# One more tile between maxima, no wait for the last maximum at a border, the maxima's parts and the norms moved to GpSimd and ScalarE, and head 0's buffers doubled

## The chip, the cores and the metric

The kernel runs on one core of a Trainium2 chip. The metric is the device time of one execution in microseconds (us). Five engines work side by side, each through its own list of instructions in order: TensorE (PE, its weight loads shown as PEld), VectorE (DVE), ScalarE (ACT), GpSimd (POOL) and SyncE (SP), which here only issues DMAs. They wait for each other by semaphores.

## The reference

Four sequences of 1024 tokens, 256 wide. The input is normalised by rows, and two branches are added to it: attention with 16 heads of 16 and a mixture of 8 experts.

```python
x = L0_attn_x                       # (4, 1024, 256)
xn = _layernorm(x, axis=-1)
x = x + attn(xn, ...) + ffn(xn, ...)

# attention: queries and keys are sums of a plain and a rotated projection
attn = jnp.einsum('bhqd,bhkd->bhqk', query, key) / scale
attn = jax.nn.softmax(attn, axis=-1)
out = jnp.einsum('bhqk,bhkd->bhqd', attn, value)
out = out @ Wo_w + Wo_b

# experts: each takes the k = 512 tokens with the highest gate score
scores = (jnp.tanh(xf @ gate_w.T) + 1.0) * 0.5
vals, idx = jax.lax.top_k(scores.T, k)
y = _layernorm(xf[flat_idx], ln_gamma, ln_beta)
h = jax.nn.gelu(einsum('knd,nfd->knf', y, fc1s) + b1s)
o = einsum('knf,ndf->knd', h, fc2s) + b2s
out = xf.at[flat_idx].add(o * kept_w[:, :, None])
```

## The kernel before

Every engine's program is written out by hand; the order of the code is the order of the work. There are three stages.

**Preparation (to about 145 us).** The input is normalised in 8 chunks of 512 tokens (`turn_xn` turns each on TensorE into PSUM banks 0 and 1, `copy_xnT` takes it out on ScalarE). Values, queries and keys are projected; queries and keys are split into three bf16 parts (`high_parts` on ScalarE, `remainders` on VectorE, `middle_parts` on ScalarE, `third_parts` on GpSimd) and stored by SyncE. Meanwhile VectorE finds each expert's threshold by 26 halvings (`probe_next`), then the indices. Head 0's projection has a path of its own (`rotate_head`, `head_high`, `head_rest`, `head_middle`, `head_low`, `store_h0`), used twice with the one pair of buffers `rot` and `parts_h0`. GpSimd gathers each expert's rows (`gather`), VectorE normalises them (`norm_rows`).

**Experts (about 145 to 392 us).** Eight experts of 512 rows, two matrix products each. Between their matmuls TensorE computes the scores from which VectorE takes the row maxima of the first group of attention (`first_max`, 32 of them, then `lead_uses`).

**Attention (from 392 us on).** There are 4 rows (sequences) of 4 groups of 4 heads, so 16 groups, counted here from 0 to 15; groups 0, 4, 8 and 12 are the first of a row. A group has 64 tiles (16 units of 4, a unit being `for p in range(PAIRS_G)`). For each tile TensorE computes 128 keys x 512 queries (`in_groups`, four matmuls on 32 columns each) into one of three PSUM banks used in rotation, and ScalarE takes the exponential (L802). A unit ends with four fp32 matmuls on the values (`values`, L1497). A softmax needs its row maxima ahead of the exponential, so while group n is worked on, the maxima of group n+1 are computed: TensorE makes a block of 128 queries x 1024 keys (8 matmuls, `side_use` "max") in a pair of banks (4 and 5, or 6 and 7), and VectorE reduces it to one column (`max_into`, L1028). 32 maxima make a group. Before a block may be written, the reduction two blocks back has to be done.

What the 32 slots of a group hold is given by `side_stream`; slots 2p and 2p+1 stand ahead of tiles 0 and 2 of unit p (`BEFORE_TILE = (0, 2)`). Each group does maxima 7 to 31 of the next group, then 0 to 6 of the one after (`AHEAD = 7`), and among them "neg": TensorE turns the 32 columns of maxima, VectorE splits them into three bf16 parts by four operations (L1042 to L1045), and SyncE puts these into the three spare rows of the next group's queries (`load_aug`), for which TensorE waits at the border of the groups (`aug_in`). With "neg" there are 33 uses for 32 slots, so one slot has two. Twice in a group "norm" turns half of the group's output (L1389), VectorE inverts its sums (L1055) and multiplies (L1056). In the first group of a row "turn" and "out" (L1393, L1424) compute the previous row's output product. The last group has no maxima.

## Time and profile before

| what | value |
|---|---|
| median of 3 runs | 1159.24 us (1157.92 to 1160.91) |
| the profiled execution, its time | 1158.73 us |
| its span in the trace | 1156.7 us |
| PE busy | 1115.6 us, 96% |
| PEld busy | 520.3 us, 45% |
| DVE busy | 817.9 us, 71% |
| ACT busy | 681.1 us, 59% |
| POOL busy | 191.8 us, 17% |

The span is the time from the first to the last instruction that the profiler saw; the profiled execution's own time holds 2 us more. Busy time of PE counts overlapping matmuls as one stretch, and a busy PE need not be one at its peak. Averages over the span mix the three stages, so the rows below are taken from single stretches.

### The profile page before, as it was taken

Reading aid. Unit: us, or ns where it says so; the run is one execution under the profiler, and the core shown is the slowest. Engines: PE = TensorE matmul, PEld = TensorE weight load, DVE = VectorE, ACT = ScalarE, POOL = GpSimd, SP = SyncE. Lnnn points to the kernel's source line nnn. Section 1 sums busy time; section 2 is a strip of 40 time slices with the busy share of each in tenths; the row PEclk is TensorE's granted clock in tenths of the full one; section 3 lists DMA queues with packets and bytes.
Section 4 is the critical chain, followed back from the end, with each engine's and each line's share of the span. In section 5 each row is a group of like instructions: output and inputs, shape, how many; then the busy total and the mean of one; then the engine's idle time right before and its main releaser. Section 6 shows DMA issues by size and latency. Waiting matters only on the chain.

```text
span 1156.7 us, 27142 instructions
## 1 busy us (share of the span) xinstructions
PE 1115.6 (96%) x11816; PEld 520.3 (45%) x11816; DVE 817.9 (71%) x1172; ACT 681.1 (59%) x1258; POOL 191.8 (17%) x146
## 2 busy tenths in 40 slices
PE   7999989999999999999999999999999999999998
PEld 6743456666666533333343333334333334433333
DVE  7489743444333888888887888888788888788802
ACT  4765431111111377777766777776677776577794
POOL 3623833444422200010000010000001000001000
PEclk8999999999999999999999999999999999999999
DMA  7844795778431102323122350330505303011001
GB/s 235 211 141 150 220 224 170 169 169 169 115 96 18 21 3 56 47 48 58 26 33 34 61 93 12 47 58 2 92 3 93 52 7 57 2 39 39 2 3 37
DMA packets 69223, 90.04 MB, mean 78 GB/s; under 512 B 9776, under 2 KB 52272, under 8 KB 69104
## 3 DMA queue, kind: packets, MB, share of 16 engines
q1 hardware_dynamic: 61728, 75.38, 29.3%
q0 software_dynamic: 7376, 12.92, 5.0%
q8 instruction: 93, 1.52, 0.6%
q14 instruction: 26, 0.21, 0.1%
HBM read 58.36 MB, written 29.52 MB: 76 GB/s over the span
## 4 chain that ended last, share of the span: by engine, by line
PE 83%; DVE 8%; DMA 2%; ACT 2%; POOL 2%; SPq 1%; issue 1%; ACTq 0%; DVEq 0%; POOLq 0%
PE PS L1368 36%; PE PS L1497 18%; PE PS L1474 8%; PE PS L1453 8%; DVE marks L1028 5%; PE PS L1256 2%; PE PS L1424 2%; PE PS L1389 2%; POOL arena L517 1%; PE PS L1238 1%; PE PS L1441 1%; DMA qk<-arena 1%; ACT expP L802 1%; PE PS L1159 1%; PE PS L1393 1%
## 5 line engine op out<-in xcount | busy, mean ns | idle before, releaser
L1028 DVE TENSOR_REDUCE marks<-PS 128x1 f32<-128x1024 f32 x512 | 604.5, 1219 | 157.5 <-PE PS L1441 87.9
L802 ACT ACTIVATE expP<-PS 128x512 f32<-128x512 f32 x1024 | 531.8, 604 | 222.0 <-PE PS L1368 221.8
L1368 PE MATMUL PS<-arena 96*32 96x512 bf16 (+1 forms) x4096 | 290.9, 380 | 9.3 <-DVE marks L1028 7.3
L1368 PE MATMUL PS<-qkbuf 99*32 99x512 bf16 (+1 forms) x3784 | 271.4, 380 | 7.1 <-DVE marks L1028 5.5
L1497 PE MATMUL PS<-expP,Vg 128*17 128x512 f32 x2048 | 264.6, 592 | 1.9 <-ACT arena L786 1.1
L1368 PEld LDWEIGHTS PS<-arena 96*32 96x32 bf16 (+1 forms) x4096 | 103.2, 95 | 209.4 <-issue 51.1
L1368 PEld LDWEIGHTS PS<-qkbuf 99*32 99x32 bf16 (+1 forms) x3784 | 94.9, 95 | 184.0 <-ACT expP L802 40.0
L775 ACT ACTIVATE arena<-PS,arena 128x512 f32<-128x512 f32 x64 | 43.8, 687 | 181.5 <-PE PS L1453 181.5
L1453 PE MATMUL PS<-arena,expP 128*128 128x512 f32 x256 | 119.5, 592 | 3.3 <-ACT arena L775 3.0
L1474 PE MATMUL PS<-expP,arena 128*128 128x256 f32 x512 | 114.9, 379 | 0.0
L555 POOL COPY Vg<-V 128x544 f32<-128x544 f32 x16 | 10.8, 714 | 607.0 <-PE PS L1497 607.0
L1474 PEld LDWEIGHTS PS<-expP,arena 128*128 128x128 f32 x512 | 96.6, 190 | 16.7 <-issue 2.8
L611 POOL DMA_INDIRECT acc<-arena,idx x32 | 50.4, 1574 | 146.0 <-DVE arena L1112 138.7
L1453 PEld LDWEIGHTS PS<-arena,expP 128*128 128x128 f32 x256 | 48.4, 190 | 52.7 <-issue 44.0
L1497 PEld LDWEIGHTS PS<-expP,Vg 128*17 128x17 f32 x2048 | 57.1, 97 | 32.0 <-ACT expP L802 5.4
L517 POOL TENSOR_TENSOR arena<-arena 128x1024 bf16<-128x1024 f32 x14 | 30.1, 2155 | 53.9 <-ACT arena L690 42.4
L1055 DVE RECIPROCAL arena<-PS 128x16 f32<-128x16 f32 x31 | 8.0, 258 | 36.7 <-PE PS L1389 36.7
L564 POOL DMA_INDIRECT arena<-table,idx x32 | 31.7, 991 | 12.6 <-issue 7.8
L1256 PE MATMUL PS<-w_v,arena 128*128 128x256 f32 x128 | 31.6, 396 | 0.0
L1238 PE MATMUL PS<-arena,w_q 128*128 128x512 f32 x64 | 30.4, 611 | 0.0
L684 ACT ACTIVATE arena<-PS,bias 128x512 bf16<-128x512 f32 x28 | 17.7, 682 | 21.3 <-PE PS L1238 13.3
L1238 PE MATMUL PS<-arena,w_k 128*128 128x512 f32 x64 | 29.7, 603 | 0.0
(187 smaller groups left out, 682.3 us busy)
## 6 DMA issues: line engine op xcount, KB each, us to landing
expP<-fc SPq DMA_DIRECT2D x16, 1024.0 KB, 7.4
qkbuf<-qk SPq DMA_DIRECT2D x96, 128.0 KB, 5.2
arena<-qk SPq DMA_DIRECT2D x96, 128.0 KB, 5.5
qk<-arena SPq DMA_DIRECT2D x14, 384.0 KB, 3.6
qk<-arena SPq DMA_DIRECT2D x14, 336.0 KB, 3.0
qkbuf<-x SPq DMA_DIRECT2D x8, 512.0 KB, 8.2
table<-qkbuf POOLq DMA_DIRECT2D x8, 512.0 KB, 7.5
acc<-expP SPq DMA_DIRECT2D x8, 512.0 KB, 3.1
```

The lines of the kernel that those rows point to most:

```text
L517: nc.gpsimd.tensor_tensor(out=parts_of(k)[:, :, 2, :], in0=rest[:, c % 2, o, :, :], in1=parts_of(k)[:, :, 1, :], op=ALU.subtract).then_inc ...
L564: nc.gpsimd.indirect_dma_start(got[:, cc, sl, :], None, table, bass.IndirectOffsetOnAxis(ap=idx[:, e, sl:sl + 1], axis=0)).then_inc(s[f"go ...
L611: nc.gpsimd.indirect_dma_start(acc, bass.IndirectOffsetOnAxis(ap=idx[:, e, sl:sl + 1], axis=0), res[:, cc, sl, :], None, compute_op=ALU.ad ...
L775: nc.scalar.activation(hT[:, f // 4, f % 4, :], PS[:, 2 + f % 2, :], ACT.Gelu_apprx_tanh, bias=b1_s[:, cc, f:f + 1]).then_inc(s["hT_done"], 1)
L802: nc.scalar.activation(expP[:, p % RING * PAIRS_KT + i // G4, i % G4, :], PS[:, score_bank(g, tile, last), :], ACT.Exp, scale=SCALE).then_ ...
L1028: return nc.vector.tensor_reduce(nmax[:, which, n], PS[:, bank:bank + 2, :].rearrange("p b k -> p (b k)"), AX.X, ALU.max, negate=True)
L1238: last = mm(PS[:, third_bank(k) + eo, :], (w_q, w_k)[o][:, kb, eo * P:(eo + 1) * P], xnT[:, kb, c * CH:(c + 1) * CH], start=kb == 0, stop= ...
L1256: last = mm(PS[:, third_bank(c) + t // 2, (t % 2) * D:(t % 2 + 1) * D], xnT[:, k, n * P:(n + 1) * P], w_v[:, k, :], start=k == 0, stop=k = ...
L1368: ins = mm(PS[part, bank, :], rows[:, at + part.start:at + part.stop], moving, start=True, stop=True)
L1453: last = mm(PS[:, 2 + f % 2, :], fc1_s[cc][:, k, f * P:(f + 1) * P], yT[:, k, :], start=k == 0, stop=k == KB - 1)
L1474: last = mm(PS[:, 4 + sl // 2, sl % 2 * D:(sl % 2 + 1) * D], hT[:, f // 4, f % 4, sl * P:(sl + 1) * P], fc2_s[cc][:, f, :], start=f == 0, ...
L1497: ins = mm(PS[LO * j:LO * j + VW, PVB, :], Vg[:, g % 2, kt, j, :], expP[:, p % RING * PAIRS_KT + i // G4, j, :], start=kt == 0, stop=kt == ...
```

## The change

- A slot now stands ahead of tiles 1 and 3 of its unit instead of 0 and 2. Ten maxima of a group are made two groups ahead instead of seven; a group has 32 maxima for its 32 slots, none has two.
- "neg" and the two "norm" leave this stream. They now take a turn in the rotation of the score banks (`ring_stream`: norm of the previous group's second half ahead of tile 14, norm of the first half ahead of tile 42, neg ahead of tile 50), and ScalarE copies them out between its exponentials (`ring_copy`).
- The maxima are split into three parts before they are turned, on GpSimd (`split_maxima`, four operations on 128 x 32), so three small bf16 matmuls turn them.
- For a norm VectorE only inverts the sums (`invert_sums`, three slots after the norm), GpSimd multiplies (`scale_sums`). GpSimd's order in a group is: copy of the values, both `scale_sums`, then `split_maxima`.
- The exponential's table is asked for right after the experts' last activation.
- Head 0's second half has buffers of its own; expert 0's rows are normalised by ScalarE (`first_rows`); GpSimd's second gather comes after its last part; the last `middle_parts` and `head_middle` come within expert 0. `turn_xn` alternates between two pairs of banks. `probe_next` uses constants in place of `step` and `nstep`.

```diff
 RING = 4 // PAIRS_KT
-BEFORE_TILE = (0, 2)
+BEFORE_TILE = (1, 3)
 MAXES = G4 * QT
-AHEAD = 7
+AHEAD = 10
 SCORES = (0, 1, 2)
...
 
-    seq = [] if last and g == NG - 1 else [("max", n, 1) for n in range(AHEAD, MAXES)] + [("neg",)]
+    seq = [] if last and g == NG - 1 else [("max", n, 1) for n in range(AHEAD, MAXES)]
     if not (last and g >= NG - 2):
-        seq = seq[:-1] + [("max", 0, 2), ("max", 1, 2)] + seq[-1:] + [("max", n, 2) for n in range(2, AHEAD)]
+        seq += [("max", n, 2) for n in range(AHEAD)]
+    assert len(seq) <= SLOTS
     extra = {}
-    if not (first and g == 0):
-        extra[6] = ("norm", 1)
-    extra[22] = ("norm", 0)
     if g == 0 and not first:
         extra |= {9: ("turn", 0), 13: ("out", 0), 18: ("turn", 1), 26: ("out", 1)}
     if last and g == NG - 1:
-        extra |= {10: ("turn early",), 20: ("norm", 0), 23: ("turn", 0), 26: ("out half", 0), 27: ("out half", 1), 29: ("out early",)}
-        del extra[22]
-    out = []
...
-    return out
+        extra |= {10: ("turn early",), 25: ("turn", 0), 27: ("out half", 0), 28: ("out half", 1), 30: ("out early",)}
+    return [([extra[slot]] if slot in extra else []) + seq[slot:slot + 1] for slot in range(SLOTS)]
+
+
+def ring_stream(n):
+
+
+    uses = {} if n == 0 else {7: ("norm", 2 * n - 1)}
+    if n == B * NG - 1:
+        return uses | {21: ("norm", 2 * n)}
+    return uses | {21: ("norm", 2 * n), 25: ("neg",)}
+
+
+def ring_start(n):
+
+    return 1 + sum(TILES + len(ring_stream(m)) for m in range(n))
+
+
+def ring_number(n, tile):
+    return ring_start(n) + tile + sum(2 * slot <= tile for slot in ring_stream(n))
+
+
+def ring_use(n, slot):
+
+    return ring_number(n, 2 * slot) - 1
+
+
+def ring_bank(r):
+
+    last = ring_start(B * NG - 1)
+    if r >= last:
+        return (6, 7, *(SCORES[(last + m + 2) % 3] for m in range(3)))[(r - last) % 5]
+    return SCORES[(r + 2) % 3]
 
...
-        lead_uses = [("max", 0, 2), ("max", 1, 2), ("neg",)] + [("max", n, 2) for n in range(2, AHEAD)]
+        lead_uses = [("max", n, 2) for n in range(AHEAD)]
...
-            def load_aug(g, count):
-
-                sp.wait_ge(s["side_done"], count)
+            def load_aug(g, number):
+
+                sp.wait_ge(s["exp_done"], number + 1)
...
+            def split_maxima(n, count):
+
+                pool.wait_ge(s["side_done"], count)
+                if n > 0:
+                    pool.wait_ge(s["exp_done"], 1 if n == 1 else ring_use(n - 2, 25) + 1)
+                m = nmax[:, n % 2, :]
+                chain(nc.gpsimd.tensor_copy(nsplit[:, 0, :], m))
+                chain(nc.gpsimd.tensor_tensor(out=nrest, in0=m, in1=nsplit[:, 0, :], op=ALU.subtract))
+                chain(nc.gpsimd.tensor_copy(nsplit[:, 1, :], nrest))
+                nc.gpsimd.tensor_tensor(out=nsplit[:, 2, :], in0=nrest, in1=nsplit[:, 1, :], op=ALU.subtract).then_inc(s["neg_split"], 1)
+
+            def scale_sums(number):
+
+                pool.wait_ge(s["inverse_done"], number + 1)
+                n, half = divmod(number, 2)
+                g = n % NG
+                o4 = turned_sums[:, half, :].rearrange("p (t h d) -> p t h d", t=4, h=G4)
+                dst = O[:, half * 4:half * 4 + 4, g * G4 * HD:(g + 1) * G4 * HD].rearrange("p t (h d) -> p t h d", h=G4)
+                nc.gpsimd.tensor_tensor(out=dst, in0=o4[:, :, :, 0:HD], in1=rsum[:, half, :, :].unsqueeze(3).broadcast_to([P, 4, G4, HD]),
+                                        op=ALU.mult).then_inc(s["norm_done"], 1)
...
             head_low(0)
-            gather(1)
             third_parts(13)
             head_rest(1)
             third_parts(14)
+            third_parts(15)
             head_low(1)
-            third_parts(15)
+            gather(1)
             for e in range(E):
...
+            def attend_row(b, first, last):
+                for g in range(NG):
+                    n = b * NG + g
+                    if 1 <= n < B * NG - 1:
+                        pool.wait_ge(s["pv_ready"], n * PAIRS_G)
+                        copy_values(*divmod(n + 1, NG))
+                    if g == 2:
                         add_bias(b + 1)
-
-            values_row(0, True)
-            for b in range(1, B):
-                values_row(b, False)
+                    for slot, u in ring_stream(n).items():
+                        if u[0] == "norm":
+                            scale_sums(u[1])
+                    if n < B * NG - 1:
+                        split_maxima(n + 1, side_base(b) + at_use(("max", MAXES - 1, 1), g, first, last))
...
-                if n > 0:
-                    act.wait_ge(s["h0_out"], 128)
-                nc.scalar.activation(parts_h0[:, 0, :], rot[:, 0, :], ACT.Copy).then_inc(s["h0_hi"], 1)
+                nc.scalar.activation(parts_h[n][:, 0, :], rots[n][:, 0, :], ACT.Copy).then_inc(s["h0_hi"], 1)
...
+            def first_rows():
+                act.wait_ge(s["row_shift_done"], 1)
+                for sl in range(4):
...
+                    if e == 0 and f == 2:
+                        middle_parts(THIRDS - 1)
+                        head_middle(1)
...
+            def ring_copy(u, r):
+
+                act.wait_ge(s["sc_ready"], r + 1)
+                if u[0] == "neg":
+                    nc.scalar.activation(nparts, PS[0:3 * MAXES, ring_bank(r), 0:P], ACT.Copy).then_inc(s["exp_done"], 1)
+                else:
+                    if u[1] >= 2:
+                        act.wait_ge(s["norm_done"], u[1] - 1)
+                    nc.scalar.activation(turned_sums[:, u[1] % 2, :], PS[:, ring_bank(r), :], ACT.Copy).then_inc(s["exp_done"], 1)
+
+            ring_copy(("neg",), 0)
+            nc.scalar.activation(spent[:, :], held[:, :], ACT.Exp)
...
-                chain(nc.vector.tensor_scalar(gain[:, :], PS[:, 2, 0:1], float(KEEP), step[:, :], ALU.is_ge, ALU.mult))
+                chain(nc.vector.tensor_scalar(gain[:, :], PS[:, 2, 0:1], float(KEEP), 0.5 ** (n - 1), ALU.is_ge, ALU.mult))
                 if n < BISECT:
-                    chain(nc.vector.tensor_scalar(cand[:, :], thr[:, :], gain[:, :], nstep[:, :], ALU.add, ALU.add))
+                    chain(nc.vector.tensor_scalar(cand[:, :], thr[:, :], gain[:, :], 0.5 ** n, ALU.add, ALU.add))
                     count_over()
-                nc.vector.tensor_scalar(thr[:, :], thr[:, :], gain[:, :], None, ALU.add)
-                nc.vector.tensor_scalar(step[:, :], step[:, :], 0.5, None, ALU.mult)
-                chain(nc.vector.tensor_scalar(nstep[:, :], nstep[:, :], 0.5, None, ALU.mult))
+                chain(nc.vector.tensor_scalar(thr[:, :], thr[:, :], gain[:, :], None, ALU.add))
...
-                    elif u[0] == "neg":
-
-                        m = PS[0:G4 * QT, bank, 0:P]
-                        chain(nc.vector.tensor_copy(nparts[:, 0, :], m))
...
-                    elif u[0] == "norm":
-
...
+            def invert_sums(number, ring):
+
+                dve.wait_ge(s["exp_done"], ring + 1)
+                if number >= 2:
+                    dve.wait_ge(s["norm_done"], number - 1)
+                half = number % 2
+                nc.vector.reciprocal(rsum[:, half, :, :], turned_sums[:, half, :].rearrange("p (t h d) -> p t h d", t=4, h=G4)[:, :, :, HD]).then_inc(s["inverse_done"], 1)
...
+                    n = b * NG + g
+                    for slot, uses_here in enumerate(side_stream(g, first, last)):
+                        if ring_stream(n).get(slot - 3, ("none",))[0] == "norm":
+                            invert_sums(ring_stream(n)[slot - 3][1], ring_use(n, slot - 3))
+                        run_side(uses_here, side_base(b) + ahead, lambda k: bank_in(g, first, last, ahead + k), g, row)
+                        ahead += len(uses_here)
...
-                if c >= 1:
-                    pe.wait_ge(s["xnT_done"], c)
+                if c == 1:
+                    pe.wait_ge(s["w_done"], 3)
+                elif c >= 2:
+                    pe.wait_ge(s["xnT_done"], c - 1 if c < 5 else c)
...
+            def ring_wait(r):
+                last = ring_start(B * NG - 1)
+                if r == last:
+                    pe.wait_ge(s["side_done"], side_base(B - 1) + before_group(NG - 1, False, True))
+                if r >= last + 2:
+                    pe.wait_ge(s["exp_done"], r - 4)
+                elif 3 <= r < last:
+                    pe.wait_ge(s["exp_done"], r - 2)
+
+            def ring_turn(u, r, n):
+                ring_wait(r)
+                if u[0] == "neg":
+                    pe.wait_ge(s["neg_split"], n + 2)
+                    for part in range(3):
+                        ins = mm(PS[MAXES * part:MAXES * (part + 1), ring_bank(r), 0:P], nsplit[:, part, :], ident_b[:, :], start=True, stop=True)
+                else:
+                    pe.wait_ge(s["pv_done"], u[1] + 1)
+                    for t in range(4):
+                        ins = nc.tensor.transpose(PS[:, ring_bank(r), t * P:(t + 1) * P], pvs[:, u[1] % 2, t * P:(t + 1) * P], ident)
+                ins.then_inc(s["sc_ready"], 1)
...
+                        if not more and sl == 1 and f == 6:
+                            pe.wait_ge(s["ident_done"], 1)
+                            ring_turn(("neg",), 0, -1)
...
-                                    source = {"neg": ("max", MAXES - 1, 1), "turn": ("norm", u[-1]), "out": ("turn", u[-1])}.get(u[0])
-                                    alone = flat[at] == source or first and k == 0 or last and g == NG - 1
+                                    source = {"out": ("turn", u[-1])}.get(u[0])
+                                    alone = source is not None and flat[at] == source or first and k == 0 or last and g == NG - 1
                                     side_use(u, use, bank_in(g, first, last, k), g, n, use if alone else use - 1)
...
-                            elif not (first and g == 0 and tile < 3):
-                                pe.wait_ge(s["exp_done"], number - 2)
-                            in_groups(score_bank(g, tile, last), qkb[g][0:AUG, 1, j, :], kt * P,
+                            if tile % 2 == 0 and tile // 2 in ring_stream(n):
+                                ring_turn(ring_stream(n)[tile // 2], ring_use(n, tile // 2), n)
+                            r = ring_number(n, tile)
+                            ring_wait(r)
+                            if first and g == 0 and tile == 0:
+                                pe.wait_ge(s["side_done"], LEAD)
+                            in_groups(ring_bank(r), qkb[g][0:AUG, 1, j, :], kt * P,
```

In the programs as built, `arena`, `qkbuf` and `marks` hold the operands, `PS` is PSUM, and the names in brackets are the semaphores waited for. TensorE before, in group 1, the unit in which neg is turned (L1368 on arena: a block for a maximum; on qkbuf: a score tile; L1385: neg; L1497: values):

```order
L1368 MATMUL PS<-arena 32x512 [waits side_done]
L1368 MATMUL PS<-arena 32x512 x7
L1368 MATMUL PS<-qkbuf 32x512 [waits exp_done]
L1368 MATMUL PS<-qkbuf 32x512 x3
L1368 MATMUL PS<-qkbuf 32x512 [waits exp_done]
L1368 MATMUL PS<-qkbuf 32x512 x3
L1385 MATMUL PS<-consts,marks 32x128 [waits side_done]
L1368 MATMUL PS<-qkbuf 32x512 [waits exp_done]
L1368 MATMUL PS<-qkbuf 32x512 x3
L1368 MATMUL PS<-qkbuf 32x512 [waits exp_done]
L1368 MATMUL PS<-qkbuf 32x512 x3
L1497 MATMUL PS<-expP,Vg 17x512 [waits exp_done]
```

TensorE now, the unit of tiles 48 to 51 of group 0 (L1458: blocks and tiles as above, L1436: neg):

```order
L1458 MATMUL PS<-qkbuf 32x512 [waits exp_done]
L1458 MATMUL PS<-qkbuf 32x512 x3
L1458 MATMUL PS<-arena 32x512 [waits side_done]
L1458 MATMUL PS<-arena 32x512 x7
L1458 MATMUL PS<-qkbuf 32x512 [waits exp_done]
L1458 MATMUL PS<-qkbuf 32x512 x3
L1436 MATMUL PS<-ident_b,arena 32x128 [waits neg_split,exp_done]
L1436 MATMUL PS<-ident_b,arena 32x128 x2
L1458 MATMUL PS<-qkbuf 32x512 [waits exp_done]
L1458 MATMUL PS<-qkbuf 32x512 x3
L1458 MATMUL PS<-arena 32x512 [waits side_done]
L1458 MATMUL PS<-arena 32x512 x7
```

The block moved behind the first tile and behind the third, and neg, which read the maxima themselves, now waits for GpSimd's parts with two tiles, a block and the values behind it.

VectorE before, across a border (L1028: a maximum, L1055 and L1056: norm, L1042: the start of neg's split):

```order
L1028 TENSOR_REDUCE marks<-PS 128x1 [waits side_ready] x11
L1055 RECIPROCAL arena<-PS 128x16 [waits side_ready]
L1056 TENSOR_TENSOR arena<-PS,arena 128x4x64 [waits dve_chain]
L1028 TENSOR_REDUCE marks<-PS 128x1 [waits side_ready] x16
L1055 RECIPROCAL arena<-PS 128x16 [waits side_ready]
L1056 TENSOR_TENSOR arena<-PS,arena 128x4x64 [waits dve_chain]
```

VectorE now, over the same kind of stretch (L1109: a maximum, L1193: `invert_sums`):

```order
L1193 RECIPROCAL arena<-arena 128x16 [waits norm_done,exp_done]
L1109 TENSOR_REDUCE marks<-PS 128x1 [waits side_ready] x18
L1193 RECIPROCAL arena<-arena 128x16 [waits norm_done,exp_done]
L1109 TENSOR_REDUCE marks<-PS 128x1 [waits side_ready] x14
L1193 RECIPROCAL arena<-arena 128x16 [waits norm_done,exp_done]
```

Only the inversions are left between the maxima; the second of a group stands ahead of the reduction of slot 24.

GpSimd now, the whole of one group and the start of the next (L581: copy of the values, L611: `scale_sums`, L599 to L602: `split_maxima`); before, only the copy stood there:

```order
L581 COPY Vg<-V 128x544 [waits pv_ready]
L611 TENSOR_TENSOR arena<-arena 128x4x64 [waits inverse_done] x2
L599 CAST arena<-marks 128x32 [waits exp_done,side_done]
L600 TENSOR_TENSOR arena<-marks,arena 128x32 [waits pool_chain]
L601 CAST arena<-arena 128x32 [waits pool_chain]
L602 TENSOR_TENSOR arena<-arena 128x32 [waits pool_chain]
L581 COPY Vg<-V 128x544 [waits pv_ready]
```

The split stands behind both multiplications of the group, and so behind the second inversion.

## Rows read from the trace of the kernel before

**Rows 1.** The page's chain that ended last, its shares by engine

```profile
PE 83%; DVE 8%; DMA 2%; ACT 2%; POOL 2%; SPq 1%; issue 1%; ACTq 0%; DVEq 0%; POOLq 0%
```

**Rows 2.** Timeline of PE over one unit of group 9: start, us, instruction

```profile
841.50 0.60 PE L1368 MATMUL PS<-arena 96*32 96x512 bf16 x8
841.94 0.61 PE L1368 MATMUL PS<-qkbuf 99*32 99x512 bf16 x8
843.32 1.03 PE L1497 MATMUL PS<-expP,Vg 128*17 128x512 f32 x8
844.18 0.60 PE L1368 MATMUL PS<-arena 96*32 96x512 bf16 x8
```

**Rows 3.** The other engines in that unit: start, us, idle before, releaser

```profile
842.16 2.35 DVE L1028 TENSOR_REDUCE marks<-PS 128x1 f32<-128x1024 f32 x2 [0.32 <-PE PS L1368]
842.44 2.06 ACT L802 ACTIVATE expP<-PS 128x512 f32<-128x512 f32 x4 [0.61 <-PE PS L1368]
843.09 0.10 PEld L1368 LDWEIGHTS PS<-qkbuf 99*32 99x32 bf16 x4 [0.39 <-ACT expP L802]
```

**Rows 4.** Timeline, a norm on PE and the block that follows it

```profile
854.91 0.66 PE L1389 MATMUL PS<-consts,arena 128*128 128x128 f32 x4
855.50 0.62 PE L1368 MATMUL PS<-arena 96*32 96x512 bf16 x8
```

**Rows 5.** Chain in order of time: three reductions in a row, at two successive borders

```profile
821.19 3.50 DVE marks L1028 x3
866.86 3.50 DVE marks L1028 x3
```

**Rows 6.** Timeline at the border that follows the last of these

```profile
868.14 0.61 PE L1368 MATMUL PS<-arena 96*32 96x512 bf16 x8 [0.46 <-DVE marks L1028]
870.50 1.99 PE L1368 MATMUL PS<-arena 96*32 96x512 bf16 x32 [0.45 <-DVE marks L1028]
```

**Rows 7.** Groups by form on POOL: count, busy, mean ns, idle before

```profile
L517 POOL TENSOR_TENSOR arena<-arena 128x1024 bf16<-128x1024 f32 x14 | 30.1, 2155 | 53.9 <-ACT arena L690 42.4 <-DVE expP L994 11.5
L548 POOL TENSOR_TENSOR rot<-rot,parts_h 128x512 f32<-128x512 f32 x2 | 2.3, 1158 | 3.3 <-ACT parts_h L749 3.3
L527 POOL CAST same_b<-consts 128x128 bf16<-128x128 f32 x1 | 0.3, 303 | 0.0
L587 POOL COPY arena<-arena 128x4 f32<-128x4 f32 x8 | 3.3, 415 | 0.2
```

**Rows 8.** A group by form on DVE, the inversion

```profile
L1055 DVE RECIPROCAL arena<-PS 128x16 f32<-128x16 f32 x31 | 8.0, 258 | 36.7 <-PE PS L1389 36.7
```

**Rows 9.** Timeline, POOL released by DVE, and POOL by itself

```profile
12.62 0.17 DVE L833 TENSOR_SCALAR ve<-mv 128x4 f32<-128x4 f32 x1
12.87 1.18 POOL L511 TENSOR_TENSOR rstd<-ve,minus_half 128x4 f32<-128x4 f32 x1 [1.12 <-DVE ve L833]
44.52 1.76 POOL L538 DMA_DIRECT2D table<-wtok  x1 [0.30 <-POOL wtok L535]
```

**Rows 10.** Timeline from the experts' end into group 0

```profile
389.57 1.23 DVE L1028 TENSOR_REDUCE marks<-PS 128x1 f32<-128x1024 f32 x1 [0.51 <-PE PS L1381]
392.49 1.05 PE L1368 MATMUL PS<-qkbuf 96*32 96x512 bf16 x16
398.00 1.92 PE L1368 MATMUL PS<-qkbuf 96*32 96x512 bf16 x32
```

**Rows 11.** Timeline of PE, the starts of groups 1, 14 and 15

```profile
437.55 0.61 PE L1368 MATMUL PS<-arena 96*32 96x512 bf16 x8 [0.45 <-DVE marks L1028]
1063.54 1.99 PE L1368 MATMUL PS<-arena 96*32 96x512 bf16 x32 [0.44 <-DVE marks L1028]
1107.07 1.04 PE L1368 MATMUL PS<-arena 99*32 99x512 bf16 x16
```

**Rows 12.** Timeline of PE, the start of expert 1

```profile
178.75 1.95 PE L1453 MATMUL PS<-arena,expP 128*128 128x512 f32 x4 [0.25 <-DMA arena<-b]
```

**Rows 13.** A group by form on DVE, one of the probes' operations

```profile
L913 DVE TENSOR_SCALAR step<-step 128x1 f32<-128x1 f32 x26 | 3.7, 143 | 0.0
```

143 lines of the change are left out of this document (57 added, 86 removed).

## The prediction

> **What bounds the kernel now.** I read the chain of waits first. Its shares by engine are the reader's first sight: TensorE carries 83% of the time [rows 1], so anything that only unloads another engine is worth what TensorE waits for it. Then the timeline of one unit of attention, which repeats some 240 times. A unit runs from 841.50 to 844.18: 2.67 us [rows 2]. A block for a maximum and a pair of tiles take 0.43 to 0.44 each (841.50 to 841.94), twice, and the values 0.86 (843.32 to 844.18). That adds up to 4 x 0.43 + 0.86 = 2.58. From 841.50 to 843.32 there are 1.82, not 1.73: 0.09 too many. The third view shows whose they are: the weights of the unit's last tile are loaded at 843.09, released by an exponential [rows 3]. The tile takes the bank of the unit's first tile, whose exponential began at 842.44 and frees it 0.65 later. VectorE's two reductions take 2.35 together and it idles 0.32, ScalarE's four exponentials 2.06 (some 0.5 apart) and it idles 0.61 [rows 3]. So TensorE works, with a slip of 0.09 a unit.
>
> A group takes 866.86 - 821.19 = 45.67 [rows 5]. 16 units of 2.67 are 42.72; the other 2.95 are two norms, each 0.59 of transposes (854.91 to 855.50) [rows 4], and the border. There three reductions stand in a row [rows 5]: TensorE has one block too many (0.43), waits 0.46 for VectorE ahead of it, and 0.45 ahead of the next group [rows 6]: 1.34. The small rest is waiting about the norms.
>
> **The change, part by part.**
>
> *The order within a unit.* Now it is tile, block, tile, tile, block, tile, values. With a unit's start as 0: the first tile starts at 0, its exponential 0.50 later (841.94 to 842.44 before), and its bank is free 0.65 after that, at 1.15. The last tile is due there at 1.49, 0.34 later: the slip goes. The third tile waits for the preceding unit's last exponential, done 0.6 ahead. Blocks are ready for VectorE 0.66 after their start (841.50 to 842.16): at 0.87 and 1.73. Reductions start at 0.87 and 2.00 (1.13 apart when they queue, 2.35 less one of 1.22 to 1.23, as in [rows 10]) and the second ends at 3.22. The block that needs its banks starts at 2.58 + 1.07 = 3.65, slack 0.4. Unit: 2.58, bounds 2.55 and 2.67 (nothing gained). I take 2.58, the sum of the rows.
>
> *Norms in the score rotation.* The four transposes stay, 0.59, without the wait about them: at a start of 0.85 in its unit the norm needs a bank whose exponential is long over. ScalarE's copy (0.5 more) fits in its 0.61 of idle time, and VectorE's inversion, 0.26 [rows 8], fits into its own 0.3. Bounds 0.55 and 0.75; I take 0.59.
>
> *neg.* Three matmuls of 128 columns: between 0.1 and 0.3, taken 0.15. But what it waits for is new. TensorE stands at neg 0.85 into unit 12 (tile, block, tile). neg needs GpSimd's split, and in GpSimd's list that stands behind the second multiplication, which needs the inversion, which VectorE does after the reduction of slot 23. Counted from the start of unit 12: the block of slot 22 started at 0.21 - 2.58 = -2.37, its reduction at -1.71; that of slot 23 starts 1.13 later at -0.58, the inversion 1.13 later at 0.55 (with the issue 0.58) and is done at 0.84. Already that is when TensorE arrives. GpSimd starts 0.08 after a VectorE result (12.79 to 12.87) [rows 9]: 0.92. Its two-input operation costs 1158 ns on 512 elements and 2155 on 1024 [rows 7], so 1.95 ns an element and 0.16 fixed: 0.66 for the 256 elements of the multiplication, and 0.72 with its broken pattern. The four of the split on 32 columns: 0.22 each by the same line (the cast on 128 took 303 ns [rows 7]), 0.88, with three waits of GpSimd for itself between them. The trace has one such wait, 0.30 ahead of a DMA [rows 9], and 0.08 from another engine; I take 0.1, the nearer in kind. Sum: 0.92 + 0.72 + 0.88 + 0.3 = 2.82, and TensorE a good 0.1 later: 2.95 against 0.85, a stall of 2.1. ScalarE and VectorE run dry in it, and TensorE, which is the bound, gets none of it back. Bounds: with operations near their fixed 0.16 each and no gaps, 1.0; with every two-input operation at the 1.18 of the small one in [rows 9], the copies at 415 ns [rows 7] and 0.3 a wait, 5.
>
> On such a hand-over the trace and a page look at the same thing. The Trainium skill (GPSIMD Engine Reference, Performance versus the Vector engine) has GpSimd's two-input addition at 4497 ns for 2048 elements and about half VectorE's rate, and its advice is to leave elementwise work on VectorE. The trace agrees: 1.95 ns an element here, 2.2 there; by the page's figure (an estimate) the multiplication takes 0.56, and the sum would be 2 us lower. Its advice speaks against this part, and the stall above is how it would show.
>
> *An ordinary group* is then 16 x 2.58 + 2 x 0.59 + 0.15 + 2.1 = 44.71, where it was 45.67: it saves 0.96. The border itself costs nothing now: 32 maxima for 32 slots, and neg's rows come 8 us ahead of it. The first groups of rows keep their turns and outputs, so they save the same. Groups 1 to 13: 13 x 0.96 = 12.5.
>
> *Group 0 loses.* The last of the lead maxima now stands ahead of the experts' very last matmul. Its reduction starts 0.2 before the stage's end and lasts till 1.0 after, and tile 0 waits for all ten. Only then does VectorE do the last expert's additions and scalings (1.33 a half), and the second block waits for these: reductions at 3.6 and 4.75, the blocks two further on at 4.85 and 6.0, unit 2 at 7.5. Before, it came 398.00 - 392.49 = 5.5 after the first block [rows 10], since the last lead reduction had begun at 389.57 [rows 10]. Loss 2.0. Three more lead maxima for one neg in the stage before: 3 x 0.43, 1.3. The rest of group 0, 437.55 - 398.00 = 39.55 [rows 10, 11], becomes 14 x 2.58 + 0.59 + 0.15 + 2.1 = 38.96: gains 0.6. Net loss 2.7 (bounds 0 and 4). The earlier table load is hidden in both, ScalarE idles there.
>
> *Group 14* has 22 blocks in 22 slots: 11 units of 2.58, 5 of some 2.2 (ScalarE's 2.06 [rows 3] and a hand-over), 2 x 0.59 and 0.15, and no stall, since no reduction is left ahead of the inversion: 40.7. Before 1107.07 - 1063.54 = 43.5 [rows 11]. Gain 2.8. *Group 15* has no blocks and ScalarE is about as loaded as TensorE; two more copies of 0.5 cost 1.0 (0 to 2).
>
> *Preparation.* Two of each probe's small operations (143 ns [rows 13], 0.06 apart) go and two scalar operands become constants: some 0.2 a probe, of 26, but the first 12 hide behind value matmuls and the others are soon bound by TensorE. With the turned chunks no longer waiting for each copy: 2 us. ScalarE no longer waits for head 0's store ahead of expert 0, which lets expert 0 start some 4 earlier, but expert 1 starts when its weights land: before, TensorE waited 0.25 for them [rows 12], so it was level with the DMA. That DMA is behind all stores of the parts. The second gather moves some 15 us back into the same crowd. I count 1 of the 4. Sum 3; bounds 0 (all hidden by DMA) and 7. Experts 1 to 7 stay as they are.
>
> **Sum** against the profiled execution's own 1158.73 (span 1156.7 and 2.0 around it; the median of the runs is 1159.24, 0.5 more): -12.5 + 2.7 - 2.8 + 1.0 - 3 = -14.6. 1144.1.
>
> **The rivals.**
>
> *A, slower: GpSimd's small operations are dear.* Place: the same wait at neg, 14 times (groups 0 to 13). If a two-input operation on 32 columns costs about what the small one in [rows 9] does (1.18) and a copy 0.415 [rows 7], the split takes 3.2 + 3 x 0.1, the multiplication stays 0.72: stall 0.92 + 0.72 + 3.5 + 0.1 - 0.85 = 4.4, price 14 x 2.3 = 32: 1176. It decides from a stall of 3.1 on, since 14.6 / 14 = 1.0 above mine. For it: that row, and the 0.30 of a self-wait. Against: that row is a power, and the straight line through the two plain ones leaves 0.16 fixed.
>
> *B, slower: the unit stays at 2.67.* If a block in the new order waits for VectorE by as much as the tile waited for ScalarE, 0.09 x 16 x 14 = 20 come back: 1164. For it: VectorE is busy for 2.35 of 2.58. Against: the slack of 0.4 above.
>
> *C, much faster: no wait at neg.* Slot 21 to slot 25 are 7 tiles, 4.5 us, which is enough for the reduction and the split alone. If GpSimd's split did not stand behind the second multiplication the stall would vanish: 14 x 2.1 = 29: 1115. Against: the order as built has it there.
>
> *D: the preparation's part is hidden whole* behind DMAs: 1147, on the forecast's side.
>
> **How the numbers follow.** Forecast with D 0.70, A 0.12, B 0.09, C 0.09. The forecast's own range is 1130 (stall 1.2) to 1157 (stall 3). To hold 8 in 10 it is widened up to B and the near part of A: 1127 to 1166. A change of 0.3% (3.5 us) is about what this measurement can tell from none. Faster by more: the forecast's cases but 0.05 of them, C, and 0.02 of B, together 0.76. Within 0.3%: 0.07, of the forecast 0.03, of B 0.03, of A 0.01. Slower: of A 0.11, of B 0.04, of the forecast 0.02, 0.17.
>
> **What would show it.** In the profile after: a unit of 2.58 in the timeline, with no weight load released by an exponential late in it; VectorE still idle for some 0.25 a unit; no three reductions in a row; one wait a group of TensorE on GpSimd's last split operation of 2.1 us, with the inversion, the multiplication and four small operations in line ahead of it, and none in group 14; groups of 44.7; unit 2 of group 0 7.5 after the experts' end; expert 1 3 us earlier and still released by its DMA. The prediction is wrong in its main term if the wait at neg is under 1 or over 3 us, in its second if units are not 2.58, and as a whole if attention from the experts' end to the last exponential changes by less than 5 us or gets longer.

## The result, and the profile after

The changed kernel takes 1155.66 us (median of 13 runs, 1150.92 to 1158.18), the kernel before 1158.27 (13 runs beside them): ratio 0.9971, 95% interval 0.9961 to 0.9981. The change wins 3 us and not 15. One of the thirteen runs of the kernel before took 1634.24 and is left out of the ratio, which is that of the means of the others. In the profiled executions the span goes from 1156.7 to 1152.8, and the account below is made between these two.

Where the 3.9 went, by stage. The first tile of a stretch ends the stage before it; the rows of before are [rows 10, 11].

| stage | before | after | change | predicted |
|---|---|---|---|---|
| start to unit 2 of group 0 | 398.00 | 399.71 | +1.71 | +0.3 |
| unit 2 to group 1 | 39.55 | 38.95 | -0.60 | -0.6 |
| groups 1 to 13 | 625.99 | 623.28 | -2.71 | -12.5 |
| group 14 | 43.53 | 41.70 | -1.83 | -2.8 |
| group 15 and the end | 49.63 | 49.16 | -0.47 | +1.0 |
| sum | | | -3.90 | -14.6 |

The timeline of TensorE in the profile after, at the starts of these stages (unit 2 of group 0, groups 1, 14 and 15; start, us, instruction):

```profile
399.71 1.91 PE L1458 MATMUL PS<-qkbuf 99*32 99x512 bf16 x32
...
438.66 0.43 PE L1458 MATMUL PS<-qkbuf 99*32 99x512 bf16 x4
...
1061.94 1.95 PE L1458 MATMUL PS<-arena 99*32 99x512 bf16 x32
...
1103.64 1.04 PE L1458 MATMUL PS<-arena 99*32 99x512 bf16 x16
```

Four of the five stages are within 1.5 of the forecast. Nearly all that is missing, 9.8, is missing in groups 1 to 13. The first rows are one unit there, the same of group 9 as in [rows 2, 3]:

```profile
841.22 0.39 PE L1458 MATMUL PS<-qkbuf 99*32 99x512 bf16 x4
...
841.87 0.61 PE L1458 MATMUL PS<-qkbuf 99*32 99x512 bf16 x8
...
842.74 0.39 PE L1458 MATMUL PS<-qkbuf 99*32 99x512 bf16 x4
842.96 1.04 PE L1586 MATMUL PS<-expP,Vg 128*17 128x512 f32 x8
843.82 0.40 PE L1458 MATMUL PS<-qkbuf 99*32 99x512 bf16 x4
```

The unit lasts 843.82 - 841.22 = 2.60, for 2.67 before and 2.58 forecast. From its start to the values it is 1.74 for four tiles and two blocks without a slip: the order works. At the border (871.48 in this profile, after group 9) unit follows unit at the same 2.60; the three reductions and the two waits of [rows 5, 6] are gone. Then neg, where the new wait was expected. The timeline of all engines there; the bracket is the idle time before, and what ended it:

```profile
858.08 0.24 DVE L1193 RECIPROCAL arena<-arena 128x16 f32<-128x16 f32 x1
858.18 0.39 PE L1458 MATMUL PS<-qkbuf 99*32 99x512 bf16 x4
858.40 0.62 POOL L611 TENSOR_TENSOR arena<-arena 128x256 f32<-128x256 f32 x1 [18.52 <-DVE arena L1193]
858.96 0.21 POOL L599 CAST arena<-marks 128x32 bf16<-128x32 f32 x1
859.25 0.25 POOL L600 TENSOR_TENSOR arena<-marks,arena 128x32 f32<-128x32 f32 x1
...
859.86 0.24 POOL L602 TENSOR_TENSOR arena<-arena 128x32 bf16<-128x32 f32 x1
860.25 0.24 PE L1436 MATMUL PS<-ident_b,arena 128*32 128x128 bf16 x3 [1.68 <-POOL arena L602]
...
861.15 1.79 PE L1586 MATMUL PS<-expP,Vg 128*17 128x512 f32 x8
...
862.64 0.72 PE L1458 MATMUL PS<-qkbuf 99*32 99x512 bf16 x4
```

Down to neg's start at 860.25 the order is the forecast one: inversion, multiplication, four small operations about 0.3 apart, and TensorE idle for 1.68. What was in no term of the sum is the lines behind it. The values that take 1.03 to 1.07 elsewhere take 1.79 here, a tile 0.72 and not 0.39. TensorE works at half speed. The profile's windows say so directly; the columns are the stretch, its length, the busy time of PE, PEld, DVE, ACT and POOL, the granted clock, the DMA share and GB/s:

```profile
860.00:861.00 1.00, 0.75 (x19) 0.56 (x23) 0.00 (x0) 0.48 (x2) 0.10 (x1) 1.00 0.00 0
861.00:862.00 1.00, 1.00 (x16) 0.43 (x12) 0.82 (x1) 0.94 (x2) 0.00 (x0) 0.68 0.01 1
862.00:863.00 1.00, 1.00 (x11) 0.27 (x6) 0.41 (x1) 0.00 (x0) 0.00 (x0) 0.50 0.10 15
863.00:864.00 1.00, 1.00 (x14) 0.55 (x10) 0.00 (x0) 0.53 (x1) 0.00 (x0) 0.50 0.05 8
864.00:865.00 1.00, 1.00 (x17) 0.55 (x13) 0.74 (x1) 0.38 (x2) 0.00 (x0) 0.62 0.00 0
865.00:866.00 1.00, 1.00 (x20) 0.56 (x16) 1.00 (x2) 1.00 (x3) 0.00 (x0) 1.00 0.00 0
```

The clock falls to 0.50 of full speed, its lower level of 1.2 GHz, about 1.1 after neg, and is back at 2.4 some 3.4 later. Half of 3.4 is lost: 1.7. The loss summed over the windows is 0.32 + 0.50 + 0.50 + 0.38 = 1.70. In this execution it happens behind four of the fourteen pauses at neg: groups 2, 5, 8 and 9. A window of 4 us over the first of the four:

```profile
519.00:523.00 4.00, 4.00 (x44) 1.88 (x44) 1.33 (x2) 2.02 (x4) 0.00 (x0) 0.63 0.05 8
```

Neg follows neg after 44.9 where no stretch lies between (906.81 to 951.75), and after 46.6 where one does (860.25 to 906.81). Before the change the granted clock stayed at full level through all of attention.

The Trainium skill (TensorE: Matmul & The Clock Gate, Terms) puts the penalty of time spent at a reduced clock at that time multiplied by one minus the ratio. By that rule a stretch of 3.4 at half rate costs 1.7, an estimate, and the trace agrees: 46.6 - 44.9.

The account of the missing 9.8 is then: four stretches, 6.8; an ordinary group of 44.90 and not 44.71, 13 x 0.19 = 2.5; each pair of a group with turns and its successor saves 101.71 - 100.70 = 1.0 where two ordinary groups save 2 x 0.77, three times 0.5 = 1.6. Against it stand 1.2 that the kernel before lost once, in group 7, waiting for one late exponential. Sum 9.7.

### The profile page after: what moved, and what is told of

Same layout as the page of the kernel before. It is cut to its first block, busy times and chain, and to the rows that moved or that the text cites. A ratio compares the mean times of both kernels' runs of the same rounds, so it can differ in the third digit from the quotient of the medians.

```text
span 1152.8 us, 27261 instructions
## 1 busy us (share of the span) xinstructions
PE 1099.7 (95%) x11830; PEld 571.1 (50%) x11830; DVE 782.3 (68%) x1020; ACT 725.0 (63%) x1310; POOL 224.3 (19%) x242
## 4 chain that ended last, share of the span: by engine, by line
PE 54%; issue 24%; DMA 6%; DVE 6%; POOL 5%; SPq 3%; ACT 2%; POOLq 0%; ACTq 0%; DVEq 0%
PE PS L1458 17%; PE PS L1586 9%; PE PS L1539 8%; PE PS L1563 8%; DMA arena<-acc 3%; PE PS L1325 2%; PE PS L1307 2%; SPq L450 2%; DVE marks L1109 2%; POOL arena L611 1%; ACT expP L882 1%; POOL arena L665 1%; DMA qk<-arena 1%; PE PS L1527 1%; PE PS L1510 1%
## 5 line engine op out<-in xcount | busy, mean ns | idle before, releaser
L1109 DVE TENSOR_REDUCE marks<-PS 128x1 f32<-128x1024 f32 x512 | 609.1, 1220 | 180.5 <-PE PS L1458 94.3
L882 ACT ACTIVATE expP<-PS 128x512 f32<-128x512 f32 x1024 | 558.2, 606 | 144.5 <-PE PS L1458 143.6
L1458 PE MATMUL PS<-arena 96*32 96x512 bf16 (+1 forms) x4096 | 310.3, 381 | 2.9 <-ACT expP L882 1.8
L1458 PE MATMUL PS<-qkbuf 99*32 99x512 bf16 (+1 forms) x3760 | 292.6, 381 | 3.4 <-DVE arena L1174 1.1
L1586 PE MATMUL PS<-expP,Vg 128*17 128x512 f32 x2048 | 271.2, 598 | 1.6 <-ACT arena L863 1.1
L1458 PEld LDWEIGHTS PS<-arena 96*32 96x32 bf16 (+1 forms) x4096 | 121.6, 96 | 165.2 <-issue 65.6
L1458 PEld LDWEIGHTS PS<-qkbuf 99*32 99x32 bf16 (+1 forms) x3760 | 111.1, 96 | 147.2 <-issue 59.3
L611 POOL TENSOR_TENSOR arena<-arena 128x256 f32<-128x256 f32 x31 | 19.3, 621 | 426.5 <-DVE arena L1193 426.5
L1586 PEld LDWEIGHTS PS<-expP,Vg 128*17 128x17 f32 x2048 | 62.4, 98 | 49.0 <-ACT expP L882 5.1
L581 POOL COPY Vg<-V 128x544 f32<-128x544 f32 x16 | 10.7, 708 | 196.0 <-PE PS L1586 196.0
```

The costliest lines, as they stand in the source:

```text
L611: nc.gpsimd.tensor_tensor(out=dst, in0=o4[:, :, :, 0:HD], in1=rsum[:, half, :, :].unsqueeze(3).broadcast_to([P, 4, G4, HD]), op=ALU.mult). ...
L882: nc.scalar.activation(expP[:, p % RING * PAIRS_KT + i // G4, i % G4, :], PS[:, ring_bank(r), :], ACT.Exp, scale=SCALE).then_inc(s["exp_do ...
L1109: return nc.vector.tensor_reduce(nmax[:, which, n], PS[:, bank:bank + 2, :].rearrange("p b k -> p (b k)"), AX.X, ALU.max, negate=True)
L1458: ins = mm(PS[part, bank, :], rows[:, at + part.start:at + part.stop], moving, start=True, stop=True)
L1586: ins = mm(PS[LO * j:LO * j + VW, PVB, :], Vg[:, g % 2, kt, j, :], expP[:, p % RING * PAIRS_KT + i // G4, j, :], start=kt == 0, stop=kt == ...
```

## The experiments

The theory: the pause at neg comes from the place of the split in GpSimd's list and from nothing else, and a pause of this length now and then brings TensorE's clock down. The rivals: the stretches belong to what stands at neg, or come from TensorE being busy nearly all the time; or another wait stands right behind the one that is seen.

### The split ahead of the multiplication

```diff
 for slot, u in ring_stream(n).items():
+    if u == ("norm", 2 * n) and n < B * NG - 1:
+        split_maxima(n + 1, side_base(b) + at_use(("max", MAXES - 1, 1), g, first, last))
     if u[0] == "norm":
         scale_sums(u[1])
-if n < B * NG - 1:
-    split_maxima(n + 1, side_base(b) + at_use(("max", MAXES - 1, 1), g, first, last))
```

> GpSimd's list alone is changed: the split of the maxima stands ahead of the group's second multiplication instead of behind it. My theory: the wait of TensorE at neg (1.68 idle and about 2.0 of delay, 14 times) comes from that place in the list alone, and the short stretches at the lower granted clock (3.4 us at 0.5, four in the profiled run of the changed kernel, each beginning about 1 us after a neg and costing 1.7) come from the pause. Both go: 1155.7 - 14 x 2.0 - 4 x 1.7 = 1121, mean granted clock 0.997, and runs closer together than 7 us. Rival 1, the clock falls for another reason (TensorE is busy nearly all the time): the pause goes, the stretches stay, 1128, mean clock 0.991 again. Rival 2, the next thing in line takes the place of the split (VectorE's last maximum): neg still waits 0.5 to 1, 1135.

Measured: 1129.96 (1128.63 to 1130.85), ratio to before 0.9744 (0.9725 to 0.9764). The timeline of group 9, GpSimd and neg:

```profile
839.74 0.21 POOL L599 CAST arena<-marks 128x32 bf16<-128x32 f32 x1 [16.42 <-DVE marks L1109]
840.63 0.24 POOL L602 TENSOR_TENSOR arena<-arena 128x32 bf16<-128x32 f32 x1
842.77 0.22 PE L1436 MATMUL PS<-ident_b,arena 128*32 128x128 bf16 x3
842.77 0.62 POOL L611 TENSOR_TENSOR arena<-arena 128x256 f32<-128x256 f32 x1 [1.90 <-DVE arena L1193]
```

The split is done 1.9 before neg wants it, and the multiplication, now behind it, is waited for by nobody. No wait takes the pause's place. From neg to neg it is 43.32 and not 44.90, so the pause was worth 1.58 a group, 22 in all. Attention is at full clock again, here as one window:

```profile
395.00:1125.00 730.00, 718.99 (x10272) 315.22 (x10271) 584.15 (x531) 587.29 (x1103) 66.15 (x113) 1.00 0.24 40
```

The stretches went with the pauses, so rival 1 is out, and with neg at once served, rival 2. By the rows that is 22 + 6.8 = 29 off the span of 1152.8, and 1124 would be left; the profiled span is 1129.0. Of the other 5, 2.9 are in the preparation: expert 1 starts at 178.38 and not 177.18, and a stretch of its own (1.7) follows, more on that below. Most of the rest are two losses that stand once each in this execution, 1.2 at a late exponential (TensorE idles 0.99 before 823.65) and 1.4 in the group from 842.77 to 887.56, where the profile shows no wait over 0.43. Both were read off the profile and not tested.

### A pause that is a little longer, and one that is shorter

The split's third operation done four times (the same values), behind the multiplication as in the changed kernel:

```diff
-chain(nc.gpsimd.tensor_copy(nsplit[:, 1, :], nrest))
+for again in range(1 if n == 0 else 4):
+    chain(nc.gpsimd.tensor_copy(nsplit[:, 1, :], nrest))
```

> The changed kernel with one of the split's four small operations done four times over in groups 1 to 14 (three more of 0.3 each, same values), so that TensorE pauses 0.9 longer at neg. Theory that a longer pause brings a lower clock more often: 14 x 0.9 = 12.6 and up to ten more stretches at 1.7 each, 1168 to 1185, mean clock down to about 0.98. Rival, the stretches have nothing to do with the pause: 1168, clock 0.991 as in the changed kernel. If the pause were not what costs the time at all: 1156.

Measured: 1181.34 (1177.14 to 1184.02), ratio 1.0187 (1.0154 to 1.0220). Neg waits 2.49, fourteen times, and ten of the fourteen are followed by a stretch. Neg of group 1 and the windows behind it:

```profile
479.80 0.24 PE L1437 MATMUL PS<-ident_b,arena 128*32 128x128 bf16 x3 [2.49 <-POOL arena L603]
```
```profile
479.00:481.00 2.00, 1.20 (x23) 0.83 (x27) 0.26 (x1) 0.83 (x3) 0.51 (x3) 0.94 0.00 0
481.00:483.00 2.00, 2.00 (x16) 0.69 (x12) 0.96 (x1) 0.59 (x1) 0.00 (x0) 0.50 0.12 20
483.00:485.00 2.00, 2.00 (x32) 1.14 (x27) 1.02 (x1) 1.23 (x3) 0.00 (x0) 0.71 0.01 1
```

Three casts of 0.3 in a list made the kernel 26 us slower. The pauses themselves are 14 x 0.81 = 11 of it, six more stretches at 1.7 another 10 (one of the ten lasts 6.8 and costs twice that); the rest is expert 1, which starts 2.4 later here (it waits 4.02 for its weights, 2.25 in the changed kernel, see below), with a stretch behind it.

The other way, the second norm one slot earlier:

```diff
-    return uses | {21: ("norm", 2 * n), 25: ("neg",)}
+    return uses | {20: ("norm", 2 * n), 25: ("neg",)}
```

> The changed kernel with the group's second norm at slot 20 instead of 21, so that VectorE inverts one reduction sooner (1.2 us) and GpSimd does multiplication and split 1.2 sooner; neg stays at slot 25. Pause about 0.5 instead of 1.7: 14 x 1.2 = 17 less. With the clock following the length of the pause: no low stretches, 1155.7 - 17 - 7 = 1132, clock 0.996. Rival (stretches whatever the pause): 1139, clock 0.991.

Measured: 1135.64 (1134.19 to 1137.77), ratio 0.9797 (0.9774 to 0.9821). The fourteen pauses are 0.53 to 0.55, and none is followed by a stretch. One of them:

```profile
847.81 0.24 PE L1436 MATMUL PS<-ident_b,arena 128*32 128x128 bf16 x3 [0.55 <-POOL arena L602]
```

14 x 1.13 and 6.8 off the span of 1152.8 make 1130.2. The profiled span is 1134.5, and the preparation is the rest: expert 1 waits 4.07 for its weights and starts 2.6 later (179.80), with a stretch of 1.7 right there.

### The same pause in another place

Is it the pause, or what stands at neg? Split first, and in groups 0 to 14 a pause far from neg, ahead of the block of slot 16, for k chained copies into a spare tile:

```diff
+if slot == 21 and n < B * NG - 1:                     # GpSimd's list
+    pool.wait_ge(s["side_done"], side_base(b) + at_use(("max", AHEAD + 14, 1), g, first, last))
+    for again in range(k):
+        ins = nc.gpsimd.tensor_copy(idle_copy[:, :], ones[:, 0:MAXES])
+        if again < k - 1:
+            chain(ins)
+    ins.then_inc(s["pause_done"], 1)
...
+if slot == 16 and n < B * NG - 1:                     # TensorE's
+    pe.wait_ge(s["pause_done"], n + 1)
```

With k = 6 and 4:

> split_first with a pause of its own in groups 0 to 14: ahead of the block of slot 16, in the middle of a group and far from neg, TensorE waits for six chained copies of 32 columns on GpSimd (0.3 each, into a spare tile), which start behind the maximum of slot 14. Estimate of the pause from the steps of the split: 1.4 to 1.9. Theory that a pause alone brings the lower clock, wherever it stands: stretches of 3.4 us at 0.5 behind some of the 15 (as 4 of 14 at 1.68), each costing 1.7: 1130 + 15 x 1.7 + 4 x 1.7 = 1162, mean clock about 0.990. Rival, the fall belongs to what stands at neg (three small matmuls, then the values): 1155, clock 0.995.

> As pause_elsewhere with four copies instead of six: a pause 0.6 shorter, about 1.0. Theory (stretches come with pauses of 1.7 and 2.5, not with 0.54): none or few here: 1130 + 15 x 1.0 = 1145, clock 0.995. If a pause of any length does it: 15 x 1.0 + 4 x 1.7 = 1152, clock 0.990.

Measured: 1140.65 (1139.93 to 1141.94), ratio 0.9849 (0.9832 to 0.9866), and 1134.86 (1133.73 to 1136.64), ratio 0.9797 (0.9778 to 0.9816). The pauses were sized wrongly, by a factor of about two and of four: a copy takes 0.26, and TensorE reaches the block late enough to find three of the copies done. They came out at 0.80 (one of the fifteen at 1.13) and at 0.26 (with three longer ones, 0.38, 0.96 and 1.94). None was followed by a stretch, and the times are near split_first's with the pauses added (1130 + 15 x 0.80 = 1142). Pauses so short could not tell the two theories apart, so k was raised to 10 and 12:

> pause_elsewhere with ten copies instead of six. There the pause came out at 0.80 and with four copies at 0.26, so 0.27 a copy: 1.9 here, a little over the 1.68 at neg. No stretch at the lower clock followed any of the 15 pauses of 0.8. Theory that the length of the pause decides, not its place: some or most groups fall now, as 4 of 14 at 1.68 did and about 11 of 13 at 2.5: 1130 + 15 x 1.9 + 4 to 10 x 1.7 = 1165 to 1176, clock 0.983 to 0.991. Rival, only the work at neg brings it: 1158, clock 0.995 to 0.997.

> The same with twelve copies: a pause of 2.4. Theory: nearly every one of the 15 is followed by a stretch: 1130 + 15 x 2.4 + 10 to 15 x 1.7 = 1183 to 1192, clock 0.98. Rival, only the work at neg: 1166, clock 0.995 to 0.997.

Measured: 1172.76 (1169.56 to 1175.59), ratio 1.0127 (1.0108 to 1.0147), and 1182.00 (1180.90 to 1188.94), ratio 1.0216 (1.0179 to 1.0253). In the first the pause is 1.88 and eight of fifteen are followed by a stretch, in the second 2.44 and again eight of fifteen. (The 11 of 13 in the expectation for ten copies is a miscount: ten of fourteen pauses of 2.49 were followed by a stretch.) Two pauses with ten copies, of groups 0 and 2, and the windows that follow them:

```profile
417.75 2.33 PE L1466 MATMUL PS<-qkbuf 96*32 96x512 bf16 x28 [1.87 <-POOL idle_copy L681]
...
511.87 1.70 PE L1466 MATMUL PS<-arena 96*32 96x512 bf16 x28 [1.88 <-POOL idle_copy L681]
```
```profile
417.00:419.00 2.00, 1.25 (x20) 0.56 (x24) 0.59 (x1) 0.37 (x1) 0.57 (x3) 0.92 0.02 4
419.00:421.00 2.00, 2.00 (x20) 0.67 (x16) 1.86 (x2) 1.31 (x3) 0.00 (x0) 0.50 0.00 0
421.00:423.00 2.00, 2.00 (x28) 0.72 (x24) 0.30 (x1) 1.06 (x3) 0.00 (x0) 0.73 0.00 0
511.00:514.00 3.00, 2.13 (x36) 0.97 (x40) 1.46 (x2) 1.24 (x3) 0.63 (x4) 1.00 0.00 0
```

The first falls to 0.50, the second, as long and at the same place in its group, keeps its clock. So neg is not needed for it, and a pause is not sure to bring it. The table has one execution of each kernel and every pause at the place in question:

| pause, us | kernel | followed by a stretch |
|---|---|---|
| 0.26 | four copies elsewhere | 0 of 15 |
| 0.54 | norm sooner | 0 of 14 |
| 0.80 | six copies elsewhere | 0 of 15 |
| 1.68 | the changed kernel | 4 of 14 |
| 1.88 | ten copies elsewhere | 8 of 15 |
| 2.44 | twelve copies elsewhere | 8 of 15 |
| 2.49 | split longer | 10 of 14 |

The sums close, set against the profiled executions, since the stretches are counted there. Ten copies: split_first's 1130.85, less 2.8 in the preparation (expert 1 starts 1.1 sooner, with no stretch behind it), + 15 x 1.88 + 8 x 1.7 = 1169.9; 1169.56 measured. Twelve: 1130.85 - 0.8 + 15 x 2.44 + 9 x 1.7 = 1182; 1181.98 measured, with nine for eight since one of the eight lasts 6.8. They close better than they should: a pause costs 0.2 more than its idle time (45.38 from pause to pause without a stretch, 856.03 to 901.41, for 43.32 + 1.88), and the two single losses in split_first's own profile make up for that. What decides which of equal pauses is followed by one stays open.

Attention has waits between these lengths too, at the start of group 0: 0.97 and, 1.3 later, 1.14 in nine kernels, and no stretch after them. In a tenth, with the blocks in their old places (next section), the second wait is 1.36, and 1.9 after it the clock falls:

```profile
398.79 4.16 PE L1458 MATMUL PS<-qkbuf 96*32 96x512 bf16 x48 [1.36 <-DVE arena L1174]
```
```profile
402.00:404.00 2.00, 2.00 (x20) 0.54 (x16) 1.35 (x2) 1.08 (x2) 1.70 (x2) 0.50 0.69 72
```

So two waits close together, neither as long as the pause at neg, were followed by a stretch once, and 1.68 is not a lower bound.

### The old places for the blocks

```diff
-BEFORE_TILE = (1, 3)
+BEFORE_TILE = (0, 2)
```

on top of the split ahead.

> As split_first, but the blocks for the maxima stand where they stood before the change (ahead of tiles 0 and 2 of a unit instead of 1 and 3). Theory: the unit goes back from 2.60 to 2.67 because its last tile waits for a bank again: 16 x 15 x 0.07 = 17 above split_first, 1138. Rival, the places make no difference once norms and neg run in the rotation: the same as split_first, 1121.

Measured: 1147.18 (1146.07 to 1148.73), ratio 0.9898 (0.9877 to 0.9920): 17.2 more than split_first. The timeline of one unit:

```profile
839.76 0.60 PE L1458 MATMUL PS<-arena 96*32 96x512 bf16 x8
...
841.06 0.68 PE L1458 MATMUL PS<-qkbuf 99*32 99x512 bf16 x8
841.57 1.03 PE L1586 MATMUL PS<-expP,Vg 128*17 128x512 f32 x8
842.43 0.60 PE L1458 MATMUL PS<-arena 96*32 96x512 bf16 x8
```

2.67 again (839.76 to 842.43), and the last tiles take 0.51 to their values and not 0.44. From neg to neg it is 44.38 and not 43.32, 1.06 or 16 x 0.07. The second term of the forecast stands: the pair of places is worth 0.07 a unit, 16 a kernel; about 1.7 of the 17.2 can be the stretch at the start of group 0 shown above.

### Expert 1's weights

In the profile after, and in every one of these kernels, TensorE idles ahead of expert 1, where it waited 0.25 before [rows 12]:

```profile
177.18 1.96 PE L1539 MATMUL PS<-arena,expP 128*128 128x512 f32 x4 [2.25 <-DMA arena<-b]
```

In thirteen profiled executions of the new preparation the wait is between 2.10 and 4.53, and ten of them have a stretch at the lower clock at its end or right behind it; before the change there was none there. Two attempts to have the weights earlier. First, their load ahead of head 0's second store in SyncE's list:

```diff
-store_h0(1)
 sp.wait_ge(s["qk_out2"], 128)
 load_expert(1, 1)
+store_h0(1)
```

> split_first with one more edit: on SyncE the load of expert 1's weights stands ahead of the second half of head 0's stores (eight stores, 6.6 us on the queue) instead of behind them. Theory: TensorE idles 2.3 to 4.1 ahead of expert 1 for these weights in the profiled runs of the new order (0.25 before the change) and works at the lower clock for 3.4 us behind it (1.7 lost) in all but the one with the shortest wait. Both go: 1130.0 - 3.2 - 1.7 = 1125. Rival, the weights share the DMA engines with stores already issued, and land no earlier: 1130.

Measured: 1129.92 (1126.05 to 1130.58), ratio 0.9746 (0.9721 to 0.9771): no change. The timeline of SyncE's queue shows why:

```profile
153.42 7.12 SPq L424 DMA_DIRECT2D qk<-arena  x4
170.13 0.39 SPq L439 DMA_DIRECT2D expP<-fc  x1
...
172.17 3.94 SPq L433 DMA_DIRECT2D qk<-qkbuf  x8
```

The queue stands still from 160.5 to 170.1. The load waits until the last stores of the parts have landed, since it writes over them, and head 0's stores had only filled that time. The rival was right in effect: the weights land no earlier. Its reason, that the weights share the DMA engines with stores already issued, is not the whole one, since the load is not even issued before these have landed. (This run and the next add to or vary a kernel with the split ahead.)

Second, on top of a version with fewer maxima ahead (below), the second gather back to its old place, before those stores:

```diff
 head_low(0)
+gather(1)
 third_parts(13)
...
 head_low(1)
-gather(1)
```

> fewer_ahead with GpSimd's second gather back where it stood before the change, ahead of third 13's parts; it then runs before the last stores of the parts and not beside them. TensorE waits 2.2 to 4.5 for expert 1's weights in all profiled runs of the new order, and their load is issued only when the last stores of the parts have landed. Theory that the eight gathers (153 to 164 in the changed kernel) slow those stores: they land 1 to 3 sooner, expert 1 starts at about 175, the low stretch behind it goes in most runs: 1127.9 - 2 to - 4 = 1124 to 1126. Rival, the stores take as long by themselves, and GpSimd's 5 us for the gather now delay head 0: 1127.9 to 1131.

Measured: 1126.87 (1126.16 to 1127.73), ratio 0.9732 (0.9718 to 0.9745), for 1127.87 without this edit, which is within the scatter. The load is still issued at 169.79 and expert 1 starts at 178.52, 4.23 late, with a stretch of 6.8 about it. The gathers are not what holds the stores up. The windows show what most of it is, here of the changed kernel:

```profile
160.00:165.00 5.00, 4.54 (x22) 3.39 (x21) 2.52 (x5) 0.00 (x0) 2.87 (x3) 1.00 1.07 390
```

The DMA share is 1.07: all sixteen DMA engines are busy, and so they are in each window of 5 us from 150 to 165, in this profile, in the one before the change and in those of the two attempts. The last of the parts' stores, issued at 159.5, lands at 168.33, and the load goes out at 168.35 (169.13 before the change). So a preparation that computes faster meets transfers that take as long as before. That is read off the profiles; no run made the transfers smaller. Two things stay open: why only 144 GB/s are moved from 150 to 155 and 390 from 160 to 165, and why in weights_first the last store lands only at 170.1, when next to nothing has moved since 168.5 (share 0.02).

### Fewer maxima ahead: better versions

```diff
-AHEAD = 10
+AHEAD = 8
...
-    return uses | {21: ("norm", 2 * n), 25: ("neg",)}
+    return uses | {21: ("norm", 2 * n), 27: ("neg",)}
```

and the same slot in the two places that wait for neg's copy.

> split_first with 8 maxima computed a group ahead instead of 10, and neg at slot 27 instead of 25, so that the last maximum before the split still comes as many slots ahead of it. Theory on group 0 (three more lead maxima in the experts' stage cost 0.43 each, and the last of them holds back tile 0 and the last expert's additions): two of them go, 0.9, and 0.5 to 1 of the wait at group 0's start: 1130.0 - 1.6 = 1128.4. Rival, neg's rows then land too late for the next group, 5 slots (6.5) after neg instead of 7: each group waits, above 1135.

Measured: 1127.87 (1123.75 to 1128.80), ratio 0.9735 (0.9718 to 0.9751), 2.1 below split_first. The two intervals overlap, so the times alone do not settle it. The start of group 0 does; the rows of split_first:

```profile
396.41 1.27 PE L1458 MATMUL PS<-qkbuf 99*32 99x512 bf16 x20 [0.97 <-DVE marks L1109]
398.82 1.53 PE L1458 MATMUL PS<-qkbuf 96*32 96x512 bf16 x20 [1.14 <-DVE arena L1174]
```

and of this kernel:

```profile
393.07 1.27 PE L1458 MATMUL PS<-qkbuf 99*32 99x512 bf16 x20
394.57 3.10 PE L1458 MATMUL PS<-qkbuf 96*32 96x512 bf16 x44 [0.24 <-DVE arena L1174]
```

Tile 0's wait of 0.97 for the last lead maximum is gone, and of the 1.14 for the last expert's additions 0.24 is left. From expert 1's start to unit 2 of group 0 it is 221.4 (176.95 to 398.36) for 224.2 (178.38 to 402.60). So the forecast named the cause of group 0's loss rightly. One step further, 7 ahead and neg at slot 28:

> fewer_ahead one step on: 7 maxima ahead, neg at slot 28, so that its rows have 4 slots (5.2) to land. By the theory on group 0 one more lead maximum goes, 0.43, and at most 0.3 of waiting: 1127.4. Rival, three rows on the queue take 1.8 to issue and some 2 to land behind neg's copy: little is left, and if the next group waits by 0.5 in each of 15, 1135.

Measured: 1121.73 (1118.97 to 1124.21), ratio 0.9683 (0.9668 to 0.9698), 6.1 below the step before, where 0.5 was expected. The timeline of TensorE around neg:

```profile
883.65 1.03 PE L1586 MATMUL PS<-expP,Vg 128*17 128x512 f32 x8
884.51 0.22 PE L1436 MATMUL PS<-ident_b,arena 128*32 128x128 bf16 x3
884.52 0.43 PE L1458 MATMUL PS<-arena 99*32 99x512 bf16 x4
```

Slot 28 is the start of a unit, and neg there runs beside the tile that follows: 884.51 and 884.52. In the middle of a unit it took 0.29 (842.77 to 843.06 in split_first). From neg to neg it is 43.08 (701.29 to 744.37) and not 43.30: 14 x 0.22 = 3.1. With 0.4 for the lead maximum, and 2.3 lost since expert 1 starts later in this execution (179.26 for 176.95), that gives the 1.3 between the two profiled executions (1123.75 and 1122.43). What is left of the 6.1 between the medians is not explained; the runs of either kernel lie 5 us apart, and their mean clocks differ (0.994 to 0.998 here, 0.994 to 0.995 there). This is the best version: 3.2% below the kernel before, where the change as it was made wins 0.3%.

## Why the prediction was wrong, step by step

*Unit.* 2.58 forecast, 2.60 measured, and shown to come from the places of the blocks. Right; the 0.02 is the rounding of rows of 0.43 to 0.44.

*Norms and neg.* 2 x 0.59 + 0.15 forecast. Each norm has 0.12 of waiting ahead of it and neg costs 0.29: 1.71 for 1.33. Mis-sized by 0.4 a group, since the norms were allowed no wait.

*The pause at neg.* Right in place, order and count: one in each of groups 0 to 13, none in group 14. Its size was too high, 2.1 for 1.58. About half of that is the chain: neg starts 2.72 into its unit (857.53 to 860.25) for 2.95. The terms: multiplication 0.62 for 0.72, the four operations 0.21 to 0.25 for 0.22, the gaps between them 0.08 for 0.1. The other half is what the sum denied, that TensorE gets some of it back: behind the pause the next tile follows neg by 0.02 (860.25, 860.27) and not by 0.29 as without one. The delay of 1.85 (neg at 2.72 for 0.87) less 0.27 is 1.58. Operations near 0.2 were read off a line through rows of 512 and 1024 elements, and the line held; rival A, with the small power of [rows 9] as its price, fell.

The Trainium skill (GPSIMD Engine Reference, Performance versus the Vector engine) has 4497 ns for 2048 elements, 2.2 ns an element, which made the estimate of 0.56 for the multiplication. The measured 0.62 lies between that and the forecast's 0.72. Whether leaving these operations on VectorE, its advice, would have cured the pause is not shown, since no run did it; split_first shows that the order in GpSimd's list cures it.

*An ordinary group.* 44.71 forecast, 44.90 measured: 16 x 2.60 + 1.71 + 1.58. The errors of the three terms above nearly cancel.

*The step that failed* is the price of the stall: the sum of an ordinary group, with "TensorE, which is the bound, gets none of it back", counted the pause at its own length only. A pause of TensorE of this length has a second price, a stretch at half clock in some of the groups, 1.7 each time, and there was no term for it, no bound and no rival. Four stretches in the profiled execution are 6.8 of the 10.7 that the sum missed. The profile before could not show it: its longest regular waits in attention were 0.45 [rows 6], and the clock was at its full level throughout attention. By its own last sign the prediction is wrong as a whole: from the experts' end to the last exponential attention takes 751 for 755 before, 4 less, where less than 5 was to count against it.

*Groups with turns* saved less than the ordinary ones, 0.5 each three times, which the sentence "they save the same" had passed over.

*Group 0.* Unit 2 at 7.5 after the experts' end forecast, 399.71 - 392.5 = 7.2 measured; the rest of it 38.96 forecast and 38.95 measured. Right, and fewer_ahead bears out the mechanism. The experts' stage got 1.6 longer (215.3 from expert 1's start to the experts' end, for 213.7), 1.3 forecast.

*Groups 14 and 15.* 40.7 forecast and 41.70 measured, 1.0 off; group 15 gained 0.5 where 1.0 was to be lost. They cancel in part and no run took them apart.

*Preparation.* 3 forecast as gain. TensorE is ready for expert 1 at 177.18 - 2.25 = 174.9, where it was 178.5 before: 3.6 earlier, where the forecast's 2 and 4 make 6. But the weights do not come earlier, and counting 3 was too much: the start moves 1.57 earlier in the profiled execution, and lies anywhere from 2.05 earlier (176.70) to 1.05 later (179.80) in the others, the middle one 0.4 earlier; and the longer wait comes with a stretch at the lower clock in ten of thirteen executions. Rival D, that DMA hides this part whole, was the nearer one, and it can be a loss.

*Rival C* described what the kernel could have been: no wait at neg. It priced that at 1115; the run of it took 1130. An ordinary group came to 43.32 for the 44.71 - 2.1 = 42.61 that this rival implies, 9 over thirteen groups; 4.3 are in the preparation (expert 1 at 178.38 for about 175.8, and its stretch), and 2.6 are the two single losses named with split_first.

## What to carry to other kernels

A wait of the engine that sets the time is to be priced twice: its length, and what TensorE's clock does behind it. Here 43 pauses of 0.26 to 1.13 us were free of that; of the 59 of 1.68 us and more, 30 were not, at 1.7 us a time. No sharp limit was found between them. Where work goes to a slow engine, its place in that engine's list matters more than its cost: four operations of 0.2 behind the wrong neighbour cost 26 us (1155.7 to 1130.0), and ahead of it nothing. If a transfer was already level with the engine that waits for it, speeding up that engine gains nothing and may turn a touch of a wait into a real pause.

## What was not expected of the hardware

- After pauses of 1.68 to 2.49 us in otherwise unbroken work (the last four rows of the table) the granted clock went from 2.4 to 1.2 GHz in 30 of 58 cases, for 3.4 us (twice for 6.8). In the changed kernel the fall came 0.6 to 1.1 us after work had been resumed; in the other kernels it came up to 1.7 us after, and in three cases the pause was not over yet. Equal pauses at the same place of a group did and did not bring it (417.75 and 511.87 above). After none of the pauses of 0.26 to 0.80 in three kernels was it seen, nor after the odd ones of 0.96, 1.13 and 1.94, but once after waits of 0.97 and 1.36 close together.
- Time and mean clock go together over the runs of the changed kernel: 1150.9 at 0.995, 1158.2 at 0.991. That the stretches behind neg are the cause of the scatter is not shown: the four runs of split_first lie within 2.2 us, but those of fewer_ahead, without the pause too, 5 apart.
- GpSimd does an operation on 32 columns in 0.21 (cast) to 0.25 (two inputs), with 0.08 between one and the next that waits for it.
